# Attention block on eight cores: who adds the last tile of a section, and where VectorE's jobs stand

## What was changed

VectorE adds tile 7 as well in every section but the last, so the denominators of those sections are one set of products, of the finished sum with ones, where they were two. Within a step VectorE drains the small jobs (means, variances, norms, bounds) ahead of its addition, and the others behind it; the job lists are put in that order, and TensorE fills in it too. The four chunks of the next image's x come at steps 7, 7, 8 and 9, where they came at 7, 8, 9 and 10. ScalarE's exponential that overwrites a section's eighth tile waits for VectorE's addition, where it waited for the denominators.

```diff
@@ -54,7 +54,7 @@
 
 
 GPS_TILES = 2
-VEC_TILES = tuple(range(GPS_TILES, MB - 1))
+VEC_TILES = tuple(range(GPS_TILES, MB))
 VEC_ADDED, GPS_ADDED = len(VEC_TILES), 2
 
 
@@ -81,23 +81,27 @@
 JOB_BANKS = (6, 7)
 
 FIRST_JOBS = [
-    (0, ("v", 2, 0)), (1, ("v", 3, 0)), (2, ("q", 0, 1, 0)), (2, ("mean",)), (4, ("q", 1, 1, 0)), (4, ("var",)),
-    (4, ("norm", "q", 0, 1, 0)), (6, ("k", 0, 1, 0)), (6, ("norm", "q", 1, 1, 0)), (8, ("k", 1, 1, 0)),
-    (8, ("norm", "k", 0, 1, 0)), (10, ("norm", "k", 1, 1, 0)), (10, ("sums", 1)), (12, ("bound", 1, 0)),
-    (12, ("v", 0, 1)), (14, ("v", 1, 1)), (16, ("q", 0, 0, 1)), (18, ("sums", 2)), (20, ("q", 1, 0, 1)),
-    (20, ("norm", "q", 0, 0, 1)), (22, ("k", 0, 0, 1)), (22, ("norm", "q", 1, 0, 1)), (24, ("k", 1, 0, 1)),
-    (24, ("norm", "k", 0, 0, 1)), (26, ("norm", "k", 1, 0, 1)), (26, ("sums", 3)), (28, ("bound", 0, 1)),
-    (28, ("v", 2, 1)), (30, ("v", 3, 1)),
+    (0, ("v", 2, 0)), (1, ("v", 3, 0)), (2, ("mean",)), (2, ("q", 0, 1, 0)), (4, ("var",)),
+    (4, ("norm", "q", 0, 1, 0)), (4, ("q", 1, 1, 0)), (6, ("norm", "q", 1, 1, 0)), (6, ("k", 0, 1, 0)),
+    (8, ("norm", "k", 0, 1, 0)), (8, ("k", 1, 1, 0)), (10, ("norm", "k", 1, 1, 0)), (10, ("sums", 1)),
+    (12, ("bound", 1, 0)), (12, ("v", 0, 1)), (14, ("v", 1, 1)), (16, ("q", 0, 0, 1)), (18, ("sums", 2)),
+    (20, ("norm", "q", 0, 0, 1)), (20, ("q", 1, 0, 1)), (22, ("norm", "q", 1, 0, 1)), (22, ("k", 0, 0, 1)),
+    (24, ("norm", "k", 0, 0, 1)), (24, ("k", 1, 0, 1)), (26, ("norm", "k", 1, 0, 1)), (26, ("sums", 3)),
+    (28, ("bound", 0, 1)), (28, ("v", 2, 1)), (30, ("v", 3, 1)),
 ]
 SECOND_JOBS = [
-    (0, ("q", 0, 1, 0)), (2, ("sums", 0)), (4, ("q", 1, 1, 0)), (4, ("norm", "q", 0, 1, 0)), (6, ("k", 0, 1, 0)),
-    (6, ("norm", "q", 1, 1, 0)), (8, ("k", 1, 1, 0)), (8, ("norm", "k", 0, 1, 0)), (10, ("norm", "k", 1, 1, 0)),
-    (10, ("sums", 1)), (12, ("bound", 1, 0)), (12, ("out", 0, 0, 1)), (14, ("out", 1, 0, 1)), (18, ("sums", 2)),
-    (20, ("out", 0, 1, 1)), (22, ("out", 1, 1, 1)), (26, ("sums", 3)), (28, ("out", 0, 0, 0)), (30, ("out", 1, 0, 0)),
+    (0, ("q", 0, 1, 0)), (2, ("sums", 0)), (4, ("norm", "q", 0, 1, 0)), (4, ("q", 1, 1, 0)),
+    (6, ("norm", "q", 1, 1, 0)), (6, ("k", 0, 1, 0)), (8, ("norm", "k", 0, 1, 0)), (8, ("k", 1, 1, 0)),
+    (10, ("norm", "k", 1, 1, 0)), (10, ("sums", 1)), (12, ("bound", 1, 0)), (12, ("out", 0, 0, 1)),
+    (14, ("out", 1, 0, 1)), (18, ("sums", 2)), (20, ("out", 0, 1, 1)), (22, ("out", 1, 1, 1)), (26, ("sums", 3)),
+    (28, ("out", 0, 0, 0)), (30, ("out", 1, 0, 0)),
 ]
 JOBS = [FIRST_JOBS, SECOND_JOBS]
 
-STATS_STEP, RSTD_STEP, GAINS_STEP, CHUNK_STEPS = 0, 4, 6, (7, 8, 9, 10)
+STATS_STEP, RSTD_STEP, GAINS_STEP, CHUNK_STEPS = 0, 4, 6, (7, 7, 8, 9)
+
+
+SMALL = ("mean", "var", "norm", "bound")
 
 DECISIONS = {15: (1, 0), 31: (0, 1)}
 
@@ -464,10 +468,8 @@
                             S, m = (T - RING) // MB, (T - RING) % MB
                             if m < GPS_TILES:
                                 act.wait_ge(added_g, GPS_ADDED * S + h + 1)
-                            elif m in VEC_TILES and h == 0:
+                            elif h == 0:
                                 act.wait_ge(added_v, VEC_ADDED * S + VEC_TILES.index(m) + 1)
-                            elif h == 0:
-                                act.wait_ge(job_filled, sums_number(S))
                         elif T == RING - 1 and h == 0:
                             act.wait_ge(weights_split, 2)
                             act.wait_ge(weights_split_g, 2)
@@ -714,10 +716,14 @@
             for bd in BODIES:
                 for s in range(STEPS):
                     T = STEPS * bd.b + s
-                    if (T - 1) % MB in VEC_TILES:
+                    for p, job in bd.at(s):
+                        if job[0] in SMALL:
+                            drain(bd, job)
+                    if T > 0 and (T - 1) % MB in VEC_TILES:
                         add(T - 1)
                     for p, job in bd.at(s):
-                        drain(bd, job)
+                        if job[0] not in SMALL:
+                            drain(bd, job)
                         if job[0] == "sums":
                             normalize_output(SECTIONS * bd.b + job[1] - 1)
                     if s in DECISIONS:
@@ -732,9 +738,10 @@
                             channel_means(bd.b + 1, 1)
                         if s == GAINS_STEP:
                             gains(bd.b + 1)
-                        if s in CHUNK_STEPS:
-                            scale_x(bd.b + 1, CHUNK_STEPS.index(s))
-                            split_x(bd.b + 1, CHUNK_STEPS.index(s))
+                        for i, step in enumerate(CHUNK_STEPS):
+                            if s == step:
+                                scale_x(bd.b + 1, i)
+                                split_x(bd.b + 1, i)
 
             dve.wait_ge(job_filled, LAST_SUMS)
             inverse(po[0], ALL_SECTIONS - 1, LAST_SUMS)
@@ -785,8 +792,11 @@
 
             def denominators(bank, S):
 
+                if S < ALL_SECTIONS - 1:
+                    pe.wait_ge(added_v, VEC_ADDED * (S + 1))
+                    return sums_of(bank, acc_v, True, True)
                 last = MB * (S + 1) - 1
-                pe.wait_ge(added_v, VEC_ADDED * (S + 1))
+                pe.wait_ge(added_v, VEC_ADDED * (S + 1) - 1)
                 sums_of(bank, acc_v, True, False)
                 pe.wait_ge(exp_done, 2 * last + 2)
                 return sums_of(bank, probs[:, last % RING], False, True)
@@ -846,7 +856,7 @@
                     pe.wait_ge(gn_link, GN0 + GN_LINKS * (bd.b + 1) + 3)
                     ins = nc.tensor.matmul(bank[:, 0:CT], group_mean[:, :], mv[:, :, 0], start=True, stop=True)
                 elif job[0] == "var":
-                    pe.wait_ge(job_drained, nth)
+                    pe.wait_ge(job_drained, bd.number(("mean",)))
                     ins = nc.tensor.matmul(bank[:, 0:CT], group_mean[:, :], gn[:, SPREAD, :], start=True, stop=True)
                 elif job[0] == "bias":
                     pe.wait_ge(w_loaded["o"], 16)
```

## The program it belongs to

```python
# x: (16, 256, 32, 32) float32, 8 groups, 8 heads of d = 32 channels, N = 1024
xn = group_norm(x, gn_scale, gn_bias).reshape(B, C, N)
q = einsum('oc,bcn->bon', wq, xn) + bq[None, :, None]     # k and v alike
attn = einsum('bhcn,bhcm->bhnm', q, k) * (1.0 / sqrt(d))
attn = softmax(attn, axis=-1)
out = einsum('bhnm,bhcm->bhcn', attn, v).reshape(B, C, N)
out = einsum('oc,bcn->bon', wo, out) + bo[None, :, None]
return x + out.reshape(B, C, H, W)
```

## The kernel as it stood

| what | of the profiled execution |
|---|---|
| its time | 233.52 us |
| span of the slowest core (core 3) | 231.7 us |
| spans of the 8 cores | 228.5 to 231.7 us |
| granted TensorE clock, mean of each core | 0.978 to 0.993 |
| PE busy | 212.8 us (92%) |
| DVE busy | 178.6 us (77%) |
| ACT busy | 161.5 us (70%) |
| POOL busy | 57.2 us (25%) |
| chain that ended last, by engine | PE 69%, DVE 16%, ACT 5%, issue 5%, DMA 2% |

### Its profile

How to read it: one execution, slowest core, us unless ns; L and a number is a source line. 1 busy time by engine, 2 the same in 40 slices (tenths; PEclk the granted TensorE clock), 3 DMA queues, 4 the chain that set the end, 5 groups by cost and what they waited for, 6 DMA issues and landing times.

```text
span 231.7 us, 3404 instructions; the slowest of 8 cores (228.5 to 231.7 us)
## 1 busy us (share of the span) xinstructions
PE 212.8 (92%) x1264; PEld 114.4 (49%) x1264; DVE 178.6 (77%) x219; ACT 161.5 (70%) x174; POOL 57.2 (25%) x31
## 2 busy tenths in 40 slices
PE   7678799699995999999999999999998998999992
PEld 7557785355361553555365535553543453345361
DVE  3587867868999964997899559969993699189962
ACT  2275299489977387899777979996777777777400
POOL 8508843100800016002500250034005300610000
PEclk9999999799999799999999999999999999999998
DMA  6936433303300012133200202440003001200203
GB/s 147 308 101 259 146 142 137 138 0 140 137 0 0 3 62 77 65 150 115 83 0 3 100 36 76 154 176 10 0 3 91 0 3 41 50 1 3 80 11 91
DMA packets 10260, 18.17 MB, mean 78 GB/s; under 512 B 1152, under 2 KB 2304, under 8 KB 10240
## 3 DMA queue, kind: packets, MB, share of 16 engines
q1 hardware_dynamic: 10240, 17.90, 22.7%
HBM read 3.22 MB, written 2.10 MB: 23 GB/s over the span
## 4 chain that ended last, share of the span: by engine, by line
PE 69%; DVE 16%; ACT 5%; issue 5%; DMA 2%; POOL 0%; SPq 0%; ACTq 0%; DVEq 0%; POOLq 0%
PE st L872 24%; PE po L887 21%; PE pj L812 7%; PE pj L752 6%; DVE acc_v L679 6%; PE pj L783 5%; ACT probs L475 4%; DMA xs<-x 2%; DVE xl L553 2%; DVE scaled L542 2%; PE st L895 1%; DVE norms L651 1%; PE pj L838 1%; PE po L752 1%; DVE part_l L636 1%
## 5 line engine op out<-in xcount | busy, mean ns | idle before, releaser
L475 ACT ACTIVATE probs<-st,neg_bound 128x1024 f32<-128x1024 f32 x128 | 137.0, 1115 | 43.2 <-PE st L872 38.8
L872 PE MATMUL st<-qs,ks 128*128 128x512 f32 x256 | 80.7, 433 | 3.0 <-ACT probs L475 2.6
L679 DVE TENSOR_TENSOR acc_v<-acc_v,probs 128x2048 f32<-128x2048 f32 x32 | 73.2, 2287 | 2.2 <-ACT probs L475 0.6
L385 POOL TENSOR_TENSOR acc_g<-probs 128x1024 f32<-128x1024 f32 x16 | 38.2, 2411 | 129.0 <-ACT probs L475 129.0
L872 PEld LDWEIGHTS st<-qs,ks 128*128 128x128 f32 x256 | 43.6, 192 | 46.9 <-ACT probs L475 27.1
L887 PE MATMUL po<-probs,v 128*32 128x512 f32 x512 | 62.7, 607 | 0.0
L887 PEld LDWEIGHTS po<-probs,v 128*32 128x32 f32 x512 | 13.6, 110 | 32.6 <-issue 30.8
L599 DVE STREAM_TRANSPOSE scratch<-pj 128x512 f32<-128x512 f32 x7 | 5.0, 711 | 20.0 <-PE pj L783 20.0
L679 DVE TENSOR_TENSOR acc_v<-acc_g,probs 128x2048 f32<-128x2048 f32 x8 | 18.3, 2284 | 0.0
L636 DVE SCALAR_TENSOR_TENSOR part_l<-pj,vec,part_h 128x512 fp32r<-128x512 f32 x13 | 9.7, 748 | 6.1 <-ACT part_h L404 6.1
L895 PE MATMUL st<-group_mean 128*128 128x128 f32 x80 | 11.6, 308 | 1.7 <-DVE group_mean L492 1.7
(11 more groups left out here) (139 smaller groups left out, 205.4 us busy)
## 6 DMA issues: line engine op xcount, KB each, us to landing
qs<-part_h SPq DMA_DIRECT2D x16, 256.0 KB, 2.5
ks<-part_h SPq DMA_DIRECT2D x12, 256.0 KB, 2.6
qs<-part_l SPq DMA_DIRECT2D x8, 256.0 KB, 2.5
ks<-part_l SPq DMA_DIRECT2D x6, 256.0 KB, 2.6
out<-xs SPq DMA_DIRECT2D x3, 512.0 KB, 4.0
xs<-x SPq DMA_DIRECT2D x4, 256.0 KB, 4.4
xs<-x SPq DMA_DIRECT2D x1, 1024.0 KB, 9.0
ks<-oh SPq DMA_DIRECT2D x4, 256.0 KB, 2.6
```

Source lines behind the costliest of these rows:

```text
L385: nc.gpsimd.tensor_tensor(acc_g[:, hs, :], probs[:, (T - 1) % RING, hs, :], probs[:, T % RING, hs, :], ALU.add).then_inc(added_g, 1)
L475: nc.scalar.activation(probs[:, T % RING, 2 * h:2 * h + 2, :], st[h][:, :, :], ACT.Exp, bias=neg_bound[:, g:g + 1], scale=SCALE).then_inc( ...
L679: nc.vector.tensor_tensor(acc_v[:, :, :], before[:, :, :], probs[:, T % RING, :, :], ALU.add).then_inc(added_v, 1)
L872: ins = nc.tensor.matmul(st[e][:, j, :], ks[0:K, g, 2 * e + j, P * m:P * m + P], qs[0:K, g, 2 * e + j, HALF * h:HALF * h + HALF], start=Tr ...
```

## Forecast, written ahead of the run

TensorE was taken to bound the kernel from the second section on, VectorE the stretch before (61.0 to 75.3 us). The sum was 234.4 - 5.6 (saved products) + 2.0 (collisions) = 230.8 us, range 228.0 to 235.4 us.

## Timing with the edit

The kernel now needs 0.58% more time.

The kernel after takes 235.28 us against 233.89 us, medians of 15 runs each; the ratio is 1.0058, with a 95% interval of 1.004 to 1.0076. The change made the kernel slower by 0.6%. The profiled execution took 235.71 us (span of core 0, the slowest: 233.9 us).

A forecast was written before the change was run, and what follows sets the result against it.

The forecast's parts named there:

- TensorE sets the pace from the second section on: From 88.0 to 110.9 us TensorE was taken as busy for all 22.90 us, VectorE for 18.50, ScalarE for 20.03.
- VectorE's idle 4.4 us ahead of the denominators: In a steady section VectorE idles 4.37 us before the denominators, so most of the extra 2.29 us addition fits there.
- the collision with GpSimd in all sections: VectorE's new addition comes just ahead of GpSimd's; some sections lose 1 to 2 us, charged 2 us for all.
- GpSimd's addition starting first and TensorE standing before the denominators in every section: Rival: new addition held up 2 to 4 us, TensorE waits in every section, about 237 us; slower overall given 0.20.
- the saving at 5.6 us: Dropped tile-8 denominator products in six TensorE-bound sections: 6.2 us at most, 5.6 us by halving a 1.85 us job.
- the section that VectorE bounds: From 61.0 to 75.3 us, the extra 2.29 us is about paid by earlier chunks of x; charged 0.

## Afterwards

### Why the prediction was wrong

The main cause of the measured outcome: VectorE's new addition of the eighth tile comes too late in the second and the sixth of the eight sections (a section is 512 queries of four heads of one image). It is held up there for 2.0 us each time by GpSimd's addition; TensorE stands 3.8 and 2.6 us before the denominators, and then works on at a lower clock. With GpSimd's additions put off until VectorE's was done, and nothing else altered, the kernel took 228.5 us instead of 235.3 us. The late addition took back more than the whole gain of the other part of the change: the new order of the jobs alone ran in 228.0 us, 2.5% faster than before, and the order together with the addition is 3.2% slower than the order alone (1.0058 by 0.9746).

Point by point:

- **The prediction held that TensorE sets the pace from the second section on, and that VectorE's idle 4.4 us ahead of the denominators hold most of the 2.29 us addition.** This step failed. It took the idle time as one that every section has and that would stay. What counts is the time from the end of VectorE's addition of tile 6, its last in the kernel before, to TensorE's arrival at the denominators. In the second section of the kernel before that was 4.2 us, because TensorE was late: it had stood 2.44 us before a v job (a projection that gives v) at 75 us, and then, on the slowest core, ran at a granted clock of 0.72 for 6 us. With the new order, which takes that wait away, and without the addition it is 0.9 us (81.5 to 82.4 us), so that 2.29 us cannot fit there, hold-up or not: with the hold-ups taken away TensorE still waited 1.9 us. In the sixth section it is 3.4 us in the kernel before, 3.6 us with the order alone and 1.9 us in the kernel after, where VectorE is later by its other additions and by an operation for the bound of the scores that GpSimd held up (2.18 us; 1.32 us in the kernel before). Into 1.9 us the 2.29 us and a hold-up of 2.0 us do not go. With the hold-ups taken away there was no wait in that section.

- **It charged 2 us for the collision with GpSimd in all sections.** The mechanism was right, and the term was too small. Without the collision the time fell by 6.8 us. The waits measured 6.4 us, 4.0 of them hold-up of the two additions. The low clock behind them cost, on the slowest core and by the same products at full clock, 0.94 + 0.88 + 1.03 = 2.9 us at the second section (denominators 1.93 for 0.99, scores 2.01 for 1.13, products with v 2.88 for 1.85 us) and 0.91 + 0.75 = 1.7 us at the sixth (1.90 for 0.99, 1.88 for 1.13). VectorE and GpSimd take turns by whole instructions: tile 7's addition took 4.26 us for 2.29, and GpSimd's pair 8.12 for 4.74. The Trainium skill says the same in "SBUF — State Buffer", section "Who interferes with whom": a VectorE operation with both inputs in SBUF and a GpSimd operation that reads SBUF block each other, and "Issue order, not op shape, decides who blocks". By that rule the first to start keeps the other out for its whole length, and the trace agrees: tile 7's addition ended 2.0 us late, after GpSimd's first one. With the chunks of x at their old steps both orders stand in one execution: on six cores GpSimd's additions came up before tile 7's and the sixth section had its wait; on two they came up during tile 7's, about 1 us into it, and VectorE lost nothing. Those two cores took 226.3 us, the others 230.2 to 233.5 us.

- **As the way in which the time could come out above, it named GpSimd's addition starting first and TensorE standing before the denominators in every section.** This was the real mechanism, in two of seven sections and not in all. At the others VectorE's addition was done when TensorE came: 0.6 us ahead at the fourth section and 2.4 us at the seventh. With tile 7 of the two late sections given back to the products with ones, the time fell to 230.9 us, but a wait of 2.5 us came up at the fourth section, the one with 0.6 us to spare.

- **It put the saving at 5.6 us, half of the 1.85 us of a job, six times.** Nearly right as TensorE's own time: a job takes 0.99 instead of 1.85 us at full clock, so 0.86 us each. Where the clock was low it took 1.93 and 1.90 us, so those two jobs saved nothing (that loss is in the clock's part above), and four saved 3.4 us. As a gain of the kernel it did not appear: even without the hold-ups, the kernel with the addition took 228.5 us and the one with the order alone 228.0 us.

- **In the section that VectorE bounds it charged 0, the extra addition being paid by earlier chunks of x.** This did not hold. From the first scores to its arrival at the second section's denominators TensorE took 53.2 us with the order alone and 54.7 us with the addition too, 1.5 us more. The chunks paid nothing: with them at their old steps the ratio to before was 1.0051 instead of 1.0058.

- **It gave the new order of the jobs no term.** That was the largest gain of the change, 5.9 us. Draining only the bound ahead of the addition, in the kernel before, gained 4.0 us, by taking away TensorE's wait of 2.44 us before the v job and the low clock behind it (1.6 us on the slowest core, by the three groups of products that were slow). A small job of 0.15 us stood behind an addition of 2.29 us, and TensorE stood behind the small job. The rest lies in the first section: from the first scores to its denominators the eight cores took 30.4 to 30.5 us with the whole order and 32.0 to 33.7 us with only the bound moved; the third and the fifth section gave 0.5 us each of it back. Which of the moved jobs does that was not tested.

- **Why the addition costs almost nothing alone and 3.2% with the new order.** In the kernel before, the addition alone gave a ratio of 1.0024. TensorE's saving went, on the slowest core, into a wait of 2.2 us at the sixth section and into longer waits before the v jobs (3.9 us in two waits, 2.4 in one without the addition); at the second section's denominators TensorE was late through the bound and met no wait. The order had cleared the path by 7.2 us up to the end of the second section's denominators; the addition made VectorE's path the longer one, and 5.4 us of that were lost again (the 1.5 us above, the wait of 3.8 us, and 0.1).

On the clock, the trace of the kernel after shows full speed until the wait of 3.81 us, then 0.50 in the 1.9 us after it and 0.58 in the next 4.9 us, then full speed again. The Trainium skill, "TensorE: Matmul & The Clock Gate", section "What's actually happening", names two levels, 1.2 and 2.4 GHz, set by how busy TensorE was of late; the 0.50 is the lower of them.

### What to carry to other kernels

Before work goes from the busiest engine to the next one, measure in each section how long the second engine's result is ready before the first engine comes for it, and do it with the first engine's own waits taken out, since the change or its neighbours may remove them: 4.2 us became 0.9 here. A long operation with both inputs in SBUF on VectorE should not come up just behind GpSimd's: one more wait that orders the two gave 2.9% here. And a tiny job that another engine waits for belongs ahead of a long one; on the slowest cores a wait of TensorE of 2.4 to 3.8 us cost another 1.6 to 2.9 us of lower clock here.

### What the runs showed of the hardware that I had not expected

- Tiny operations are held up as well as long ones. In the kernel after a group-norm operation on 128x2 values took 2.32 us where 0.16 is usual, since it started at 35.07 us, just behind GpSimd's addition of 34.98 us; the product for the bound took 2.18 us at 157.94 us, for 0.17.
- VectorE and GpSimd alternated at the second section: VectorE's tile 6, GpSimd's first, VectorE's tile 7, GpSimd's second. One hold-up thus brought the next.
- A wait of TensorE does not always cost clock, and its length alone does not decide it. In the kernel before all eight cores stood 2.43 to 2.45 us before the same v job; the scores behind it took 0.92 to 0.93 us, full speed, on four of them and 1.70 to 1.71 us on the other four. With the addition alone a wait of 2.2 us was followed by scores of 1.12 us, full speed, while with GpSimd put off one of 1.85 us was followed by 5.8 us at a granted clock of 0.71. What decides was not found.
- A norm's product placed ahead of a projection, not behind it, makes a pair of steps 0.15 us longer (5.73 for 5.59 us). The cause was not looked for.
